# Row loads of the routed groups: from SyncE's weight stream to ScalarE's, one group earlier in the program

## The diff under test

The row loads of all routed groups but the first, and those of the shared window behind them, leave SyncE's program. ScalarE issues them, for group w + 2 at the end of window w: behind its conversion of the fourth weight piece of the next window (and, in the window ahead of the first routed group, behind the copies of that group's transposed rows), ahead of `weight_round` and of the conversions of the fifth and sixth pieces. The waits for the slot of `xs` stay the same. SyncE keeps the loads of the first routed group.

```diff
--- before.py
+++ after.py
@@ -570,19 +570,11 @@
                     if c == 3 and len(layer1_of(w - 1)) == 1:
                         load_layer1(layer1_of(w - 1)[0])
                     if c == 5:
-                        for b, (b0, m) in enumerate(blocks[w]):
-                            if w == R0:
-                                sp.wait_ge(s_scat, 16 * TT * K0)
-                                sp.wait_ge(s_late, 16 * NLATE * SWIN // P)
-                            elif slot_before(w, b) is not None:
-                                sp.wait_ge(s_xtr, block0[R0] + slot_before(w, b))
-                                sp.wait_ge(s_slot, slot_before(w, b))
-                            if routed(w):
-                                sp.dma_start(xs[0:m, b, :].bitcast(I32),
-                                             xs_dram[BASES[r] + b0:BASES[r] + b0 + m, :]).then_inc(s_xsl[b], 16)
-                            else:
-                                sp.dma_start(xs[0:m, b, 0:2 * C].bitcast(I32), late_dram[b0:b0 + m, 0:C])\
-                                    .then_inc(s_xsl[b], 16)
+                        for b, (b0, m) in enumerate(blocks[w] if w == R0 else []):
+                            sp.wait_ge(s_scat, 16 * TT * K0)
+                            sp.wait_ge(s_late, 16 * NLATE * SWIN // P)
+                            sp.dma_start(xs[0:m, b, :].bitcast(I32),
+                                         xs_dram[BASES[r] + b0:BASES[r] + b0 + m, :]).then_inc(s_xsl[b], 16)
                     if n - NSTG < NPC:
                         sp.wait_ge(s_cv0, n - NSTG + 1)
                     else:
@@ -901,6 +893,25 @@
                 src = bank[4 if w == 0 else 6 if w < R0 else 7][:, :].bitcast(F16).rearrange("p (k n) -> p k n", n=P)
                 act.copy(xT(w % 2, wide[w])[:, :, b0:b0 + m], src[:, :, 0:m]).then_inc(s_xTs, 1)
 
+            def load_rows(w, b):
+
+                b0, m = blocks[w][b]
+                if slot_before(w, b) is not None:
+                    act.wait_ge(s_xtr, block0[R0] + slot_before(w, b))
+                    act.wait_ge(s_slot, slot_before(w, b))
+                if w == R0 + 1 and b == 0:
+                    act.wait_ge(s_scat, 16 * TT * K0)
+                if routed(w):
+                    r0 = BASES[w - R0] + b0
+                    act.dma_start(xs[0:m, b, :].bitcast(I32), xs_dram[r0:r0 + m, :]).then_inc(s_xsl[b], 16)
+                else:
+                    act.dma_start(xs[0:m, b, 0:2 * C].bitcast(I32), late_dram[b0:b0 + m, 0:C]).then_inc(s_xsl[b], 16)
+
+            def load_after(w):
+
+                for b in range(len(blocks[w]) if R0 < w <= R1 else 0):
+                    load_rows(w, b)
+
             def convert(w, c):
 
                 n = NPC * group(w) + c
@@ -942,6 +953,7 @@
                 if w + 1 == R0:
                     for b in range(len(blocks[R0])):
                         rows_in(R0, b)
+                load_after(w + 2)
                 for j, m in enumerate(layer1_of(w)):
                     if j == 0:
                         weight_round(m)
```

## What the kernel has to compute

```python
x = rmsnorm(ln(t)) ; probs = softmax(x @ router_weight)          # T=1024, H=512, E=16
aff = top 4 of probs per token, zero elsewhere
gate, up = split(x @ gate_up_proj[e])                            # 512 -> 2 x 1024, every expert
routed = sum_e aff[:, e] * (silu(gate) * up) @ down_proj[e]      # 1024 -> 512
shared = (silu(x @ shared_gate_w) * (x @ shared_up_w)) @ shared_down_w
t = t + routed + shared
...
_weight_quant(w): s = 1 / clip(mean(|w|), 1e-5); clip(round(w * s), -1, 1) / s   # second mixture's Wg, Wd
```

## The kernel as it stood

| what | value |
|---|---|
| median of 3 runs | 1143.24 us (1141.63 to 1144.89) |
| the profiled execution | 1142.27 us, span 1140.5 us |
| busy over the span | PE 891.0 us (78%), DVE 716.4 (63%), ACT 500.8 (44%), POOL 211.1 (19%) |
| stretch 292 to 329 us, an early routed group | PE busy 37.00 of 37 us, granted clock 1.00 |
| stretch 640 to 680 us, a late routed group | PE busy 33.10 of 40 us, DVE 23.91, ACT 22.18, granted clock 0.91, DMA engines 0.73 busy |
| row loads of 128 rows | 264.5 KB each, 9.2 us from issue to landing (median) |

### One profiled run, no edit

How to read it: one execution, slowest core, us unless ns; L and a number is a source line. 1 busy time by engine, 2 the same in 40 slices (tenths; PEclk the granted TensorE clock), 3 DMA queues, 4 the chain that set the end, 5 groups by cost and what they waited for, 6 DMA issues and landing times.

```text
span 1140.5 us, 16251 instructions
## 1 busy us (share of the span) xinstructions
PE 891.0 (78%) x6127; PEld 618.8 (54%) x6127; DVE 716.4 (63%) x1298; ACT 500.8 (44%) x635; POOL 211.1 (19%) x216
## 2 busy tenths in 40 slices
PE   5878999839999999999986798779779621824653
PEld 4425866526666766677765675667667421601212
DVE  5376657425556567666856555665665687866973
ACT  3522412325455455655575565466456100124651
POOL 4000102820100111111111100100110000526554
PEclk8999999959999999999997898898889855655665
DMA  9992051476665667668867876885781830014127
GB/s 332 346 366 83 20 185 51 170 260 204 193 216 162 190 218 220 184 202 278 266 222 232 266 256 181 276 265 183 249 285 39 309 145 0 1 65 157 38 68 191
DMA packets 144814, 215.92 MB, mean 189 GB/s; under 512 B 10476, under 2 KB 90476, under 8 KB 144477
## 3 DMA queue, kind: packets, MB, share of 16 engines
q1 hardware_dynamic: 132571, 184.45, 47.4%
q0 software_dynamic: 11184, 30.09, 10.0%
q10 hardware_dynamic: 978, 0.30, 0.1%
HBM read 159.52 MB, written 55.29 MB: 188 GB/s over the span
## 4 chain that ended last, share of the span: by engine, by line
PE 41%; DVE 23%; ACT 11%; DMA 10%; issue 8%; POOL 7%; SPq 0%; DVEq 0%; ACTq 0%; POOLq 0%
PE ps L2010 23%; PE ps L2020 9%; DMA xbs<-xs_rows 6%; ACT wbuf L912 4%; POOL xs_rows L715 3%; DVE wbuf L1385 3%; ACT wbuf L927 2%; PE ps L2000 2%; DVE hbuf L1365 2%; PE ps L1932 1%; PE ps L2032 1%; POOL xg_rows L778 1%; DVE bst L1113 1%; ACT wbuf L917 1%; DMA wbuf<-og_rows,back 1%
## 5 line engine op out<-in xcount | busy, mean ns | idle before, releaser
L2010 PE MATMUL ps<-area,wbuf 128*128 128x256 f16 (+11 forms) x3840 | 452.9, 281 | 1.7 <-ACT area L902 1.7
L2010 PEld LDWEIGHTS ps<-area,wbuf 128*128 128x128 f16 x3840 | 381.6, 100 | 65.9 <-issue 3.4
L1385 DVE SCALAR_TENSOR_TENSOR wbuf<-area,wbuf 128x2048 f16<-128x2048 f32 x102 | 232.3, 2291 | 156.5 <-ACT wbuf L912 156.5
L2020 PE MATMUL ps<-wbuf,area 128*128 128x512 f16 (+5 forms) x960 | 212.7, 381 | 2.8 <-DVE area L1374 2.6
L912 ACT ACTIVATE wbuf<-area 128x2048 f16<-128x2048 f32 x102 | 192.6, 1905 | 0.0
L724 POOL DMA_INDIRECT acc_rows<-xbs,slot x40 | 66.2, 1655 | 580.7 <-DVE xbs L1419 420.0
L2020 PEld LDWEIGHTS ps<-wbuf,area 128*128 128x128 f16 (+5 forms) x960 | 99.4, 104 | 108.1 <-DVE area L1374 3.6
L1365 DVE SCALAR_TENSOR_TENSOR hbuf<-ps,sil 128x512 f32<-128x512 f32 (+11 forms) x112 | 60.4, 539 | 53.6 <-PE ps L2010 48.0
L2000 PE MATMUL ps<-ident,xbs 128*128 128x128 f16 (+11 forms) x384 | 31.1, 230 | 79.1 <-DMA xbs<-xs_rows 68.6
L890 ACT CAST area<-hbuf 128x512 f16<-128x512 f32 (+5 forms) x48 | 28.6, 595 | 138.4 <-DVE hbuf L1365 138.4
L883 ACT ACTIVATE sil<-ps 128x512 f32<-128x512 f32 (+11 forms) x112 | 52.8, 471 | 48.4 <-PE ps L2010 48.3
(11 more groups left out here) (359 smaller groups left out, 978.3 us busy)
## 6 DMA issues: line engine op xcount, KB each, us to landing
area<-_L_ffn_gate_up_proj_dram SPq DMA_DIRECT2D x128, 512.0 KB, 4.5
area<-in_L_ffn_down_proj_dram SPq DMA_DIRECT2D x32, 1024.0 KB, 7.7
xs_rows<-area SPq DMA_DIRECT2D x1, 17192.5 KB, 52.1
wbuf<-in_L_ffn_Wg_dram SPq DMA_DIRECT2D x8, 1024.0 KB, 8.0
wq_rows<-wbuf SPq DMA_DIRECT2D x9, 768.0 KB, 9.1
xbs<-xs_rows SPq DMA_DIRECT2D x24, 264.5 KB, 9.2
area<-L_ffn_shared_gate_w_dram SPq DMA_DIRECT2D x8, 512.0 KB, 8.2
area<-n_L_ffn_shared_up_w_dram SPq DMA_DIRECT2D x8, 512.0 KB, 8.6
```

The lines of the kernel that those rows point to most:

```text
L1385: dve.scalar_tensor_tensor(out=ring[:, at, 1, :], in0=stage[:, n % NSTG, :], scalar=WSCALE, in1=ring[:, at, 0, :], op0=ALU.mult, op1=ALU.s ...
L2010: last = pe.matmul(to[:, j * n:(j + 1) * n], ring[:, slot_of(w, k2 // 2), wh, n0:n0 + P], xT(at, n)[:, xh * CC + k, :], start=first, stop= ...
L2020: last = pe.matmul(to[0:m, :], hT(n)[:, kk, hh, b0:b0 + m], ring[:, slot_of(w, 4 + kk // 4), wh, n0:n0 + C], start=(kk == 0 and hh == 0 an ...
```

## On the chip

Run time went down by 3.4%.

The changed kernel takes 1104.62 us (median of 4 runs, 1104.25 to 1106.29), against 1144.07 us for the kernel before, timed beside it: ratio 0.966, 95% interval 0.9638 to 0.9681. That is 39.5 us less, where 28 were forecast.

A forecast was written before the change was run, and what follows sets the result against it. TensorE was taken to bound the earlier groups, the VectorE and ScalarE loop the late ones once rows are in time. Gains of 25, about 1 and about 2 us were summed to 28 us: 1143 to 1115 us, range 1096 to 1128.

The forecast's parts named there:

- The direction, the place and the limit: Last seven groups: late row loads come in time, faster (0.94); the VectorE and ScalarE loop close behind limits the gain.
- the 53.1 us: TensorE's waits for rows in the last seven groups, 46.2 us in six plus 6.9 us in one; not all gained.
- The period of a late group: One late group's time, set by VectorE and ScalarE: from 40.65 to 36.4 us, net 4.2 us less.
- the two idle times of VectorE: Late group: 3.46 us before a split and 1.90 us before the activation product, 5.4 us freed by timely rows.
- 25 us for six groups: Gain in six of the last seven groups, at net 4.2 us each.
- The second idle time: VectorE's 1.90 us before the activation product in a late group, put down to rows and their follow-up work coming late.
- the price of ScalarE's issues: Late group: two loads issued by ScalarE add 1.17 us, by SyncE's cost, to the gapless VectorE and ScalarE handover.
- The small terms: Gains outside the six late groups: about 1 us in the first of the seven, about 2 us at the second routed group.
- The start of the routed groups: An earlier issue of the second routed group's rows gives about 2 us.
- The tenth group: First of the last seven groups, held by two rounding bursts: gains only about 1 us.
- ScalarE's issues in the early groups: Earlier groups, bound by TensorE: ScalarE's extra issues cost nothing.
- The case in which the change gains nothing: ScalarE pays about 3 us per issue ahead of rounding, 6 us against 5.4 us; ends near 1147 us; slower given 0.03.

## Afterwards

### Why the prediction was right, and where it was short

**The direction, the place and the limit held.** The prediction said that rows of the last seven groups arrive late, that asking for them earlier ends that, and that the 53.1 us for which TensorE waits cannot all be had, because VectorE and ScalarE form a second loop close behind. The main cause of the measured 39.5 us is that the rows are asked for 14.7 us earlier against the end of a group (652.00 us with the group's end at 665.96, before 678.63 with 677.90), ahead of ScalarE's rounding of the second layer's weights, and so are there when TensorE comes to transpose them. With the loads left on SyncE and only issued two weight pieces earlier, 8 us earlier against the end of a group, the kernel took 1106.4 us, the same within its interval as the 1104.6 us of the change. The change of queue is not needed for it, though it helps by itself: with ScalarE issuing at about the old time, 1.3 us later against the end of a group, the kernel took 1126.7 us, and the loads landed in 6.6 us instead of 10.6. The Trainium skill says, on its page "DMA: Bandwidth & Descriptors", section "Issuing engines are not separate DMA queues", that DMAs from different engines run on the same 16 DMA engines, and that several issuers only save the time of issuing. The run with SyncE alone agrees, at 1106.4 us. The landing that falls by 4 us at about the same time of issue, in a kernel 19 us faster than before, is more than the sequencer's time of about 0.4 us for an issue, and there the measurement decides.

**The period of a late group held in its main term.** One group took 40.65 us before. The prediction took off the two idle times of VectorE that it put down to late rows, 3.46 us ahead of a split and 1.90 us ahead of an activation product, 5.4 us in all. In the six groups before, from the eleventh to the sixteenth, these two idle times add up to 5.4, 5.6, 5.3, 5.6, 3.8 and 3.0 us, 28.6 us together; the groups then took 5.6, 6.0, 5.5, 5.7, 4.0 and 3.2 us less, 29.9 us together. Almost all of the gain in these groups is these idle times. That VectorE and ScalarE set the new 35 us, and neither TensorE's matmuls nor the weight loads, is shown by the rounding: with most of it left out, 2.3 us less in each group, at unchanged matmuls and loads, the periods fell to 32.3 to 33.3 us and the kernel to 1085.4 us. Of TensorE's 53.1 us, 20.8 us came back as waits for VectorE's sums over the second layer's weights.

**The second idle time has a cause that the prediction did not name.** Behind a wait for rows of 6.90 us TensorE restarted slowly: in the kernel before its granted clock was 0.50, the level of 1.2 GHz, from 648.8 to 654 us and 1.00 from 655 us on, and 48 matmuls took 7.25 us. After the change 48 such matmuls took 5.08 us, at a granted clock of 1.00 (700 to 711 us). VectorE's 1.90 us were a wait for these matmuls, so the late rows cost it twice, by their lateness and by the slower matmuls behind them. Over the span TensorE was busy for 11.5 us less, at the same matmuls.

**The step that failed is the price of ScalarE's issues.** The prediction charged two issues with 1.17 us in each late group, read from the time that SyncE's sequencer spends on them, and so came to 4.2 us net and 25 us for six groups. Measured, the two issues lie under a copy and a conversion that ScalarE's engine is still busy with, and cost nothing: the rounding starts at 724.30 us, while that conversion's last 0.1 us runs. With each row load of the late groups issued as four, so eight issues in a late group and 3.4 us of the sequencer's time, ScalarE stood idle behind them for 8.3 us in six groups, 1.4 us each, and the kernel took 12.6 us more than the changed one beside it; six more issues of 0.4 us paid in full would have been 2.4 us in each group. The Trainium skill describes this on its page "Advanced Engine Details and Errata", section "Sequencer and Instruction Queues": the sequencer pushes an engine instruction into a queue, where it waits for its semaphores and resources, and reads the next one. The trace agrees: an issue starts at 722.14 us, and the conversion that stands ahead of it in the program starts at 722.49. With the 1.17 us put back to zero, six groups at 5.4 us come to 32 us instead of 25. That is too much again, since the last two groups had only 3.8 and 3.0 us of the two idle times; the measured 29.9 us lie between.

**The small terms were too small.** The start of the routed groups was put at 2 us and gave 3.9: the second group's rows had cost TensorE 2.2 us of waiting and then a restart below full clock (granted clock 0.92 between 248 and 290 us before, 0.96 after). It gave that much although ScalarE's three issues are not hidden there, with 1.07 us of idle ahead of a conversion. In a second profiled execution of the changed kernel this part gave 2.8 us. The tenth group was put at 1 us and gave 2.5. Behind the last group 1.9 us were gained, where nothing was forecast. In the three profiled executions that took 262 us there (the changed kernel twice, and the one with SyncE issuing earlier) the granted clock of the last 62 us was 0.67; in the kernel before it was 0.56 over its last 64 us. Why the clock differs there stays open.

**ScalarE's issues in the early groups cost nothing,** as forecast: the third to ninth groups took 263.3 us before and after. In such a group TensorE was busy for all 37 us of the stretch from 292 to 329 us before.

**The case in which the change gains nothing** was that ScalarE pays 3 us for each issue. An issue took 0.38 us of the sequencer (median), and what lay under running work was free; even with eight in a late group the kernel took 28 us less than before.

### What to carry to other kernels

A late load is to be cured first by where it stands in program order: find the earliest point at which its buffer and its address are known, on whichever engine, and see what stands between it and that point. How much of the bottleneck's wait is won is decided by the loop behind it, so subtract only the idle times that the load causes on that loop's engines, not the wait of the engine that waits longest. An issue on ScalarE cost here about what outlasted the instruction running ahead of it; put it behind a long one.

### What the runs showed of the hardware

- Row loads of up to 264.5 KB from ScalarE's queue, issued 1.3 us later against the end of a group, landed in 6.6 us (median), from SyncE's behind weight pieces in 10.6 us in the kernel before.
- A wait of 4.4 us cost TensorE more than itself: the eight transposes behind it took 1.03 us against 0.61 us and the 48 matmuls of 240 columns 6.88 us against 5.08, with a granted clock of 0.50 for the first 3.6 us against 1.00 throughout, and VectorE waited 1.53 us for them.
- Three issues on ScalarE were free where a copy of 0.47 us and a conversion of 1.91 us ran over them (317.91 to 319.23 us), and cost 1.07 us behind a copy of 0.53 us alone.
